# The first block of every expert computed with its weights read in place, in a token tower with 16 experts

### What is the reference?

```
h = tok(ids, taus)                       # word + npi + posi + modal + seg + two time terms, layer norm
h = h + attention(layernorm(h))          # 12 heads of 16, RMS norm of q and k
z = layernorm(h);  normed = z * rsqrt(mean(z * z) + eps) * ln_w
probs = softmax(normed @ w_router)       # 16 experts
expert = argmax(probs)
keep  = position of the token in its expert's queue of this sequence <= 64
y     = relu(normed @ wi[expert]) @ wo[expert]    # wi 192 x 768, wo 768 x 192
out   = h + z + max(probs) * where(keep, y, normed)
```

### Which lines change?

Tiles 0 to 3 take the first block of experts 0 to 3, 4 to 7, 8 to 11 and 12 to 15, whether those have tokens or not, and TensorE reads their weights where they lie. The plan covers the remaining 64 blocks (16 tiles), whose weights are copied as before. The lists now lie one behind another, 1024 entries for each expert, so that a slot number is a sum of two terms. The scratch tiles are ordered anew, and experts 10 to 15 are loaded in another order and at other points. The diff, cut to its core:

```diff
+NFIXED = NE // NB
+NPLAN = NTILE - NFIXED
...
-        xn = [arena(D) for _ in range(2)]
-        xT_pair = arena(4 * P)
-        xT = [xT_pair[:, u * 2 * P:(u + 1) * 2 * P] for u in range(2)]
-        squares = [arena(2 * HEADS * (HD + 1)).rearrange("p (h d) -> p h d", d=HD + 1) for _ in range(2)]
+        terms_2 = arena(8 * D).rearrange("p (k u d) -> p k u d", k=4, u=2)
+        words = [arena(2 * D).rearrange("p (u d) -> p u d", u=2) for _ in range(2)]
+        terms_3 = arena(8 * D).rearrange("p (k u d) -> p k u d", k=4, u=2)
+        arena(4 * D)
         qk_pad = [arena(2 * HEADS * HPAD) for _ in range(2)]
+        arena(WCOL - 4 * HEADS * HPAD)
         turned = arena(4 * CHUNKS * P)
         kT, qT = ([turned[:, (2 * k + u) * CHUNKS * P:(2 * k + u + 1) * CHUNKS * P] for u in range(2)] for k in range(2))
         terms_0 = turned[:, 0:8 * D].rearrange("p (k u d) -> p k u d", k=4, u=2)
-        words = [arena(2 * D).rearrange("p (u d) -> p u d", u=2) for _ in range(2)]
-        terms_2, terms_3 = (arena(8 * D).rearrange("p (k u d) -> p k u d", k=4, u=2) for _ in range(2))
-        arena(WCOL_SPARE - 20 * D - 2 * 2 * HEADS)
-
+        arena(WCOL - 4 * CHUNKS * P)
...
+        h_all = arena(NSEQ * D)
         v_pair = arena(2 * HEADS * HPAD)
...
+        xn = [share_a(D) for _ in range(2)]
+        xT_pair = share_a(4 * P)
+        xT = [xT_pair[:, u * 2 * P:(u + 1) * 2 * P] for u in range(2)]
+        squares = [share_a(2 * HEADS * (HD + 1)).rearrange("p (h d) -> p h d", d=HD + 1) for _ in range(2)]
...
-        plan_room = carver(weights, 12 * WCOL, 13 * WCOL)
+        plan_room = carver(shared, 2 * HEADS * HPAD, WCOL)
...
-        lists = nc.dram_tensor("expert_lists", [BT * NLISTS, 1], I32).ap()
+        lists = nc.dram_tensor("expert_lists", [NE * SLOTS, 1], I32).ap()
...
-                    load_expert(13)
+                    load_expert(11)
+                if i == 4:
+                    load_expert(10)
+            load_expert(14)
+            for u in range(2):
+                sp.wait_ge(sem(f"p_kT{u}"), NPAIR)
+                sp.wait_ge(sem(f"p_qT{u}"), NPAIR)
+            load_expert(12)
             store_and_load(NPAIR - 2, [])
-
-            sp.wait_ge(sem("p_sT0"), NPAIR)
-            sp.wait_ge(sem("p_sT1"), NPAIR)
-            for e in (10, 11):
-                load_expert(e)
-
-            sp.wait_ge(sem("p_logit0"), NPAIR)
-            sp.wait_ge(sem("p_logit1"), NPAIR)
-            sp.wait_ge(sem("rows0"), 16)
-            sp.wait_ge(sem("plan"), N_PLAN)
-            load_expert(12)
-            sp.wait_ge(sem("rows1"), 16)
-            load_expert(NE - 2)
-            load_expert(NE - 1)
+            for u in range(2):
+                sp.wait_ge(sem(f"p_sT{u}"), NPAIR)
+            load_expert(13)
+            for u in range(2):
+                sp.wait_ge(sem(f"p_logit{u}"), NPAIR)
+            load_expert(15)
...
-                pool.wait_ge(sem("blk_entry"), 1)
+                if q >= NFIXED:
+                    pool.wait_ge(sem("blk_entry"), 1)
...
-                freed(act, sem(("b_hid", "b_y")[part]), q)
-                for e in range(max(NB * q, ARENA_FIRST), min(NB * q + NB, NE)):
-                    act.wait_ge(sem(f"weights{e}"), 80)
+                if q > NFIXED:
+                    act.wait_ge(sem(("b_hid", "b_y")[part]), q)
+                else:
+                    act.wait_ge(sem("weights"), 80 * ARENA_FIRST)
+                    for e in range(ARENA_FIRST, NE):
+                        act.wait_ge(sem(f"weights{e}"), 80)
...
-            act.wait_ge(sem("blk_col"), 1)
-            act.wait_ge(sem("weights"), 80 * ARENA_FIRST)
-            last_at = [last_column(0), None]
-            take_last(0, 0)
-            take_last(0, 1)
+                return act.value_load(blk_col[(NB - 1) * BT:(NB - 1) * BT + 1, q - NFIXED:q - NFIXED + 1], min_val=0, max_val=(NE - 1) * WCOL)
+
+            last_at = [None, None]
             turn_rows(0)
             relu(0)
             for q in range(NTILE):
                 if q + 1 < NTILE:
-                    last_at[(q + 1) % 2] = last_column(q + 1)
-                    take_last(q + 1, 0)
+                    if q + 1 > NFIXED:
+                        last_at[(q + 1) % 2] = last_column(q + 1)
+                        take_last(q + 1, 0)
                     turn_rows(q + 1)
                 turn_hid(q)
-                if q >= 1:
+                if q > NFIXED:
                     take_last(q, 1)
                 if q + 1 < NTILE:
                     relu(q + 1)
+                if q == NFIXED - 2:
+                    act.wait_ge(sem("blk_col"), 1)
+                    last_at[NFIXED % 2] = last_column(NFIXED)
+                    take_last(NFIXED, 0)
+                if q == NFIXED - 1:
+                    take_last(NFIXED, 1)
...
+                V.tensor_scalar(blk_idx[:, :], blk_idx[:, :], half_pos[:, 0:1], None, ALU.subtract).then_inc(sem("halves"), 1)
+                V.scalar_tensor_tensor(blk_entry[:, 0:NFIXED], half_pos[:, :].broadcast_to([P, NFIXED]), 1.0 - SLOTS // BT, blk_first[:, :],
+                                       ALU.mult, ALU.add).then_inc(sem("halves"), 1)
...
-                rank_step(V.tensor_tensor(c, list_edge[:, :].unsqueeze(1).broadcast_to([P, count, SPLIT]), at.unsqueeze(2).broadcast_to([P, count, SPLIT]), ALU.is_lt))
-                rank_step(V.tensor_reduce(split, c, AX, ALU.add))
-                rank_step(V.scalar_tensor_tensor(at, at, float(NLISTS), col, ALU.mult, ALU.add))
                 assert ranked[0] == RANK_STEPS * (b + 1)
-                V.scalar_tensor_tensor(slots[:, first:first + count], split, 1.0 - BT * NLISTS, at, ALU.mult, ALU.add).then_inc(sem("slots"), 1)
+                V.tensor_tensor(slots[:, first:first + count], at, col, ALU.add).then_inc(sem("slots"), 1)
...
+            planned(V.tensor_scalar(more, total[:, :], 0.5 - BT / 2, ROUND_BT, ALU.add, ALU.add))
+            planned(V.tensor_scalar(more, more, -ROUND_BT, None, ALU.add))
+            planned(V.tensor_tensor_scan(cum, plan_ones[:, :], more, 0.0, ALU.mult, ALU.add))
+            V.tensor_scalar(spare, more, -1.0, float(SLOTS), ALU.mult, ALU.add).then_inc(sem("spare"), 1)
+            planned(V.tensor_scalar(nth, blk_idx[:, :], float(BT), cum[:, NE - 1:NE], ALU.add, ALU.min))
+            planned(V.tensor_tensor(big, over(cum), nth.unsqueeze(2).broadcast_to([P, NPLAN, NE]), ALU.is_lt))
+            dve.wait_ge(sem("spare"), 1)
             planned(V.tensor_tensor(big2, big, over(spare), ALU.mult))
             planned(V.tensor_reduce(length, big2, AX, ALU.add))
-            V.scalar_tensor_tensor(blk_entry[:, :], length, list_step[:, 0:1], nth, ALU.add, ALU.add).then_inc(sem("blk_entry"), 1)
+            V.scalar_tensor_tensor(blk_entry[:, NFIXED:NTILE], length, half_pos[:, 0:1], nth, ALU.add, ALU.add).then_inc(sem("blk_entry"), 1)
             planned(V.tensor_reduce(ej, big, AX, ALU.add))
             V.tensor_scalar(blk_col[:, :], ej, float(WCOL), None, ALU.mult).then_inc(sem("blk_col"), 1)
+            planned(V.tensor_tensor(by_block, total[:, :].rearrange("p (q k) -> p q k", k=NB),
+                                    of_block[:, :].unsqueeze(1).broadcast_to([P, NFIXED, NB]), ALU.mult))
+            planned(V.tensor_reduce(counts, by_block, AX, ALU.add))
+            planned(V.tensor_scalar(blk_pen[:, 0:NFIXED], counts, half_pos[:, 0:1], BIG, ALU.is_le, ALU.mult))
+            dve.wait_ge(sem("blk_entry"), 1)
+            planned(V.scalar_tensor_tensor(within, ej, -float(SLOTS), blk_entry[:, NFIXED:NTILE], ALU.mult, ALU.add))
+            planned(V.tensor_tensor(big, over(expert_iota[:, :]), ej.unsqueeze(2).broadcast_to([P, NPLAN, NE]), ALU.is_equal))
+            planned(V.tensor_tensor(big2, big, over(total[:, :]), ALU.mult))
+            planned(V.tensor_reduce(length, big2, AX, ALU.add))
+            planned(V.tensor_tensor(within, within, length, ALU.is_ge))
+            planned(V.tensor_tensor(late, blk_idx[:, :], nth, ALU.is_ge))
+            planned(V.tensor_tensor(within, within, late, ALU.add))
+            planned(V.tensor_scalar(blk_pen[:, NFIXED:NTILE], within, BIG, None, ALU.mult))
 
             def take_weights(q, part, blocks):
 
                 lo, hi = ((0, WI_COLS), (WI_COLS, WCOL))[part]
-                freed(dve, sem(("b_hid", "b_y")[part]), q)
-                for e in range(max(NB * q, ARENA_FIRST), min(NB * q + NB, NE)):
-                    dve.wait_ge(sem(f"weights{e}"), 80)
+                if q > NFIXED:
...
-            at = [columns(0), None, None]
-            take_weights(0, 0, (0, 1, 2))
-            at[1] = columns(1)
-            take_weights(0, 1, (0, 1, 2))
...
+            at = [None, None, None]
+            at[NFIXED % 3] = columns(NFIXED)
+            take_weights(NFIXED, 0, (0, 1, 2))
+            at[(NFIXED + 1) % 3] = columns(NFIXED + 1)
+            take_weights(NFIXED, 1, (0, 1, 2))
             for q in range(NTILE):
-                if q + 1 < NTILE:
```

(137 more changed lines are left out.)

1 line of the change is left out of this document (removed).

### Where does the old version spend its time?

One profiled execution on the slowest core, in us unless ns is written; L12 is line 12 of the kernel. 1 busy time (PEld: TensorE's weight loads), 2 busy tenths in 40 slices (PEclk: granted clock), 3 DMA queues, 4 the chain that ended last, 5 costly groups with the idle time before them and its releaser, 6 DMA issues.

```text
span 364.7 us, 10053 instructions
## 1 busy us (share of the span) xinstructions
PE 317.1 (87%) x3788; PEld 200.4 (55%) x3802; DVE 273.7 (75%) x758; ACT 195.1 (54%) x328; POOL 183.6 (50%) x179
## 2 busy tenths in 40 slices
PE   8997898799899999889999870786799999999970
PEld 3533666666667777667777640343355655555540
DVE  7676996854879889997757768663788898898940
ACT  2534654533466666646665621253577777787740
POOL 5778580787368671017200154733247667666421
PEclk9996999965999999999999996799699999999996
DMA  3436930224716965190606076179011221222100
GB/s 76 120 96 170 284 106 16 68 47 66 203 30 139 267 120 135 57 253 21 185 15 189 11 216 172 32 213 264 14 54 41 56 67 46 60 56 65 47 11 0
DMA packets 34496, 37.26 MB, mean 102 GB/s; under 512 B 5783, under 2 KB 32189, under 8 KB 34446
## 3 DMA queue, kind: packets, MB, share of 16 engines
q1 hardware_dynamic: 25680, 24.20, 23.3%
q0 software_dynamic: 8192, 11.84, 14.6%
q10 hardware_dynamic: 576, 0.59, 0.5%
HBM read 30.18 MB, written 6.82 MB: 101 GB/s over the span
## 4 chain that ended last, share of the span: by engine, by line
PE 41%; DVE 30%; issue 9%; POOL 5%; DVEq 5%; DMA 3%; SPq 2%; ACT 1%; POOLq 0%
PE psum L1543 7%; PE psum L1277 6%; DVE shared L1220 6%; PE psum L1278 5%; PE psum L1521 4%; DVEq L1224 4%; PE psum L1347 4%; PE psum L1333 3%; PE psum L1526 2%; POOL shared L406 2%; DMA weights<-in_wo 2%; POOL weights L406 2%; DVE small L877 2%; PE psum L1414 2%; PE psum L1533 2%
## 5 line engine op out<-in xcount | busy, mean ns | idle before, releaser
L1220 DVE COPY shared<-weights 128x1152 f32 x120 | 86.0, 772 | 24.9 <-issue 11.4
L749 ACT COPY shared<-weights 128x1152 f32 x40 | 46.1, 1154 | 14.5 <-DVE blk_col L1211 9.1
L537 POOL DMA_INDIRECT tower_out<-shared,oidx x20 | 26.4, 1319 | 44.1 <-DVE shared L1234 39.1
L1543 PE MATMUL psum<-shared 128*32 128x192 f32 x960 | 43.7, 331 | 2.3 <-DVE shared L1234 2.1
L1543 PEld LDWEIGHTS psum<-shared 128*32 128x32 f32 x960 | 30.6, 111 | 20.8 <-issue 15.0
L1521 PE MATMUL psum<-shared 128*32 128x384 f32 x320 | 31.3, 510 | 6.5 <-DVE shared L1220 6.0
L1277 PE MATMUL psum<-shared,weights 96*128 96x192 f32 (+1 forms) x96 | 35.0, 448 | 0.0
L1278 PE MATMUL psum<-shared,weights 97*128 97x192 f32 (+1 forms) x96 | 31.7, 413 | 0.0
L958 DVE TENSOR_REDUCE guard<-psum 128x12 bf16<-128x1536 f32 x16 | 28.1, 1754 | 4.2 <-PE psum L1333 4.2
L445 POOL TENSOR_TENSOR small<-small,mhalf 128x2 f32<-128x2 f32 x16 | 12.4, 773 | 36.1 <-DVE small L885 35.9
L464 POOL TENSOR_TENSOR small<-small,mhalf 128x4 f32<-128x4 f32 x8 | 8.7, 1087 | 37.8 <-DVE small L997 37.8
(11 more groups left out here) (199 smaller groups left out, 692.3 us busy)
## 6 DMA issues: line engine op xcount, KB each, us to landing
weights<-in_wo SPq DMA_DIRECT2D x16, 576.0 KB, 7.2
weights<-in_wi SPq DMA_DIRECT2D x32, 192.0 KB, 4.4
weights<-in_wi SPq DMA_DIRECT2D x32, 96.0 KB, 4.8
token_rows<-shared SPq DMA_DIRECT2D x14, 192.5 KB, 2.5
tower_out<-shared SPq DMA_DIRECT2D x14, 96.0 KB, 2.8
token_rows<-shared ACTq DMA_DIRECT2D x2, 192.5 KB, 3.6
blk_token<-expert_lists,blk_entry POOLq DMA_INDIRECT x20
shared<-token_rows,blk_token POOLq DMA_INDIRECT x20, 3.3
```

The source lines that it names most:

```text
L537: G.indirect_dma_start(out=out, out_offset=bass.IndirectOffsetOnAxis(ap=oidx[q % 2][:, :], axis=0), in_=res[q % 2], in_offset=None, bounds ...
L749: S.copy(w_now[NB - 1][:, lo:hi], weights[:, bass.ds(last_at[q % 2] + lo, hi - lo)]).then_inc(sem(("wi_last", "wo_last")[part]), 1)
L1220: V.tensor_copy(w_now[k][:, lo:hi], weights[:, bass.ds(at[q % 3][k] + lo, hi - lo)]).then_inc(sem(("wi_now", "wo_now")[part]), 1)
L1543: last = T.matmul(psum[q % 2][k * BT:(k + 1) * BT, 3, 0:D], hidT[:, c * P + k * BT:c * P + (k + 1) * BT], w_now[k][:, WI_COLS + c * D:WI_C ...
```

### How fast was the old version?

| | before |
|---|---|
| median of 3 runs | 368.81 us (368.74 to 369.1) |
| span of the profiled execution, first to last instruction | 364.7 us |
| mean granted TensorE clock | 0.935 of full speed |
| PE / DVE / ACT / POOL busy | 87% / 75% / 54% / 50% of the span |
| PE busy from 200 to 236 us, 236 to 265, 265 to 355 | 21.6, 22.1 and 87.7 us |
| copies of weights by VectorE / ScalarE | 86.0 us, 120 copies / 46.1 us, 40 copies |

### Faster or slower?

Run time went up by 3.0%.

The change made the kernel slower: 379.39 us (379.08 to 380.51, 4 runs) against 368.77 us, a ratio of 1.030 (95% interval 1.026 to 1.034). The profiled execution has a span of 377.6 us against 364.7. These two are 12.9 us apart, more than the medians, because the profile of the kernel before is of a quick execution: in 28 later executions its span was 366.2 us at the median.

The account below looks back on a forecast made before the run. TensorE was taken to set the pace of the expert tiles, except for one wait. Savings of 7.9 + 0.7 + 1.8 = 10.4 us led from 368.8 to 358.4 us, range 356.6 to 360.8.

Parts of the forecast that it names:

- the new slot numbers: Slot-number work of each batch: three dependent VectorE steps dropped, 1.8 us saved in all.
- The rival that was named: Attention stage: earlier transfers share queues with word rows, list stores and gathers, delaying every turn; about 370 us, slower 0.03.
- TensorE's stall before tile 4: Expert tiles: the wait for the last weight transfer, with slower matmuls behind it, is removed; 7.9 us saved.
- tile 1's wait for a copy: Tile 1: reading weights in place should remove its wait for a VectorE copy; 0.69 us saved.
- From tile 4 on: Later tiles: all as before; VectorE may limit a few more tiles by 0.05 to 0.1 us each.

### Why was the prediction wrong?

**The outcome and its main cause.** The forecast was 358.4 us, and the kernel took 379.39 us, 10.6 us more than before. The main cause is the list layout, a part of the change that the forecast counted as a gain. The token numbers are stored to DRAM by indirect stores of 4 bytes each, 128 to a sequence. Before the change two neighbouring tokens of an expert went 2 KB apart, since then 4 bytes apart. With the changed kernel's lists spread to 2 KB again, at the price of the three steps that this needs, and everything else left changed, it took 359.05 us, 20.3 us less. With the 4-byte layout alone put into the kernel before, that kernel took 385.63 us instead of 367.94.

**The step that failed.** The forecast called the new slot numbers a saving of three dependent VectorE steps per batch, worth 1.8 us in all, and priced nothing else of them. It read the layout as arithmetic only; what the numbers are used for, the addresses of 2048 words that are stored in three batches, was not asked. So the term that failed is the one of the slot numbers: forecast as 1.8 us saved, and with its addresses it cost 20.3 us. The saving itself is there. In the last batch, from the first addition to the slot number, 0.66 us are left of 1.37, and in the second batch the work that TensorE needs comes 0.95 us after that addition instead of 1.93. It is about ten times smaller than the cost.

**Where the cost shows.** It has two parts. Behind the first batch of list stores, ScalarE, VectorE and TensorE stood still for about 9 us and SyncE issued nothing for 7, and the stretch from the first list store to the last slot numbers grew from 57.9 to 68.0 us. Some of that growth is TensorE's clock: after standing still it was at the lower of its two levels (1.2 GHz) from 180 to 190 us, where it had the higher one before, and the same four transposes that took 0.60 us ahead of the hole took 1.09 us behind it. Behind the last store the first list read waited 12.99 us instead of 1.65, and the stretch from the last slot numbers to tile 0 grew from 12.5 to 24.2 us. Together that is 21.7 us. The DMA engines were busy for 0.91 of the time from 172 to 188 us, at 52 GB/s; before they were busy for 0.38, at 113 GB/s. Over the 24 us from the first list store on, a packet that stores token rows took 569 ns on average instead of 72. The list stores are only 8 KB in all, and those of the first batch have short packets in the trace (15 ns before and after). What they cost shows in other stores, in weight loads (packets up to 3.9 us) and in instruction transfers at the same time.

Why the first hole stops ScalarE and VectorE stays open: by the trace, the matmuls whose results they take up behind it were done by 174.6 us. Instruction supply is a candidate: the idle time of ScalarE and VectorE is not ended by another engine of the core, and an instruction transfer of 8 KB that started at 175.4 us took 5.1 us instead of 0.74. But the trace does not name it as the thing waited for, and it was over at 180.5 us, while the first engine went on at 182.1.

**The rival that was named.** The forecast gave as the strongest way to a slower kernel that the earlier weight loads delay the attention stage, and held it unlikely because the gathers are over by then. It was right to hold that unlikely. With the lists spread to 2 KB, the earlier loads moved 169 GB/s from 172 to 188 us and TensorE was busy for 15.70 of those 16 us. But it was the only rival, and so 0.96 for faster rested on one way of going wrong where there was another. That way ran through the DMA engines too, from another cause.

**The tiles.** The forecast took 7.9 us for TensorE's stall before tile 4, where the last weights came late, and 0.69 us for tile 1's wait for a copy, 8.6 us. Measured from tile 0's first product to tile 4's: 28.8 us before and 20.1 after, 8.7 us less, in the two profiled executions. The last weights no longer end a wait, and tiles 1 to 4 follow each other every 5.34 us. Whether reading in place or loading earlier gives more of the 8.7 us was not tried apart. With the layout harmless the kernel is 8.9 us faster than before (359.05 against 367.94), and those 8.9 us do not have the 1.8 us of the slot numbers in them: 8.6 us were forecast for just these parts. The mechanism held, but that the figures meet so closely is partly luck. In three profiles of the kernel before with other distances in its lists (128, 64 and 32 bytes) and the same loads, the stretch from tile 0 to tile 4 takes 30.9, 29.5 and 31.4 us. Against these the tiles give 9.4 to 11.2 us, and some of it is lost elsewhere: in its profile the changed kernel with spread lists began tile 0 at 238.15 us, the kernel before at 236.29, and from tile 4 on it took 100.8 us, the kernel before 99.6.

**From tile 4 on.** "As before" held for the changed kernel, 100.0 us against 99.6.

**Size and distance of the stores.** The Trainium skill, in "DMA: Bandwidth & Descriptors" under Specifications, states that below 512 bytes a transfer is not at line rate and the engine does a read-modify-write. That rule goes by the size of a transfer, and the list stores are 4-byte words in every run here: by it alone the run with 4 bytes between neighbours (385.63 us) and those with 128, 64 and 32 bytes (369.38, 368.38 and 368.65 us) should be alike. Whether the engine did a read-modify-write shows in no run. That several stores lie within the same 512 bytes is not enough for the cost either, as they do at 128 bytes' distance and below. Why 4 bytes apart is slow, be it several writes to one short piece of memory at a time or something else, the runs do not show.

### What carries over to other kernels?

When a change makes index arithmetic simpler, look at the addresses that come out of it as at an operation of its own: an indirect store of single words to neighbouring addresses can cost far more than the steps that kept them apart (20.3 us against 1.8 forecast for the steps). Here a distance of 32 bytes between neighbours was enough, which a multiplication of the slot number and a table eight times as large give without the three steps; that combination with the changed kernel was not run. And where a high DMA share comes with few GB/s, as here 0.91 with 52 GB/s, look also at the small stores that were issued just before, and not only at the packets that took long: here those were not the cause.

### What did the runs show of the hardware?

- Indirect stores of 4-byte words, with neighbours of a list 4 bytes apart: the kernel before took 385.63 us with them, against 367.94 us at 2 KB. At 128, 64 and 32 bytes it took 369.38, 368.38 and 368.65 us, none of them to be told from the kernel before.
- The cost falls on others too. The first batch of dense list stores was issued by 174.3 us, and its last packet started at 187.2 us (in the kernel before, 174.9 and 177.4). In that time row-store packets took up to 5.6 us each, while the packets of these list stores stayed at 15 ns on average.
- Behind such stores ScalarE and VectorE stood still together for 8.4 to 9.0 us, in both kernels that had them, with idle time that no other engine ended; TensorE waited for ScalarE. The five profiles with wider lists have no such idle time.
